# A transformer layer on eight cores: VectorE's order at the head of a slot, a later load of v's weights, and reordered ends

## The edit

At the head of a slot VectorE takes `sums` and the first `scale_values` ahead of `variance`. The load of v's weights waits for the first swap of k (`k_sw[0]`) in place of the first transpose (`h_tr[0]`). In the first slot the copies of the next keys come ahead of the statistics of block 2, and the preparation of the gate's weights (`prep_norm`, `prep_logits` and their partners on VectorE and ScalarE) moves forward. At the end, a feed-forward piece comes ahead of the last statistics on TensorE, and VectorE takes the last norm ahead of the last addition. `TURNS` and `END` follow. No instruction is added or removed.

```diff
--- before.py
+++ after.py
@@ -90,10 +90,10 @@
 
 
 
-TURNS = ("ST", "K0", "K1", "Q0", "Q1", "U0", "U1", "U2", "U3", "V0", "V1", "P0", "P1",
-         "V2", "V3", "R1", "R2", "G", "F0", "F1", "F2", "F3")
+TURNS = ("ST", "K0", "K1", "Q0", "Q1", "U0", "U1", "U2", "R1", "U3", "V0", "V1", "P0",
+         "P1", "V2", "R2", "V3", "G", "F0", "F1", "F2", "F3")
 END = ((NBLK, "ST"), (NBLK, "P0"), (NBLK, "P1"), (NBLK, "G"), (NBLK, "F0"),
-       (NBLK, "F1"), (NBLK + 1, "ST"), (NBLK, "F2"), (NBLK, "F3"), (NBLK + 1, "P0"),
+       (NBLK, "F1"), (NBLK, "F2"), (NBLK + 1, "ST"), (NBLK, "F3"), (NBLK + 1, "P0"),
        (NBLK + 1, "P1"), (NBLK + 1, "G"))
 
 
@@ -402,7 +402,7 @@
         def gpsimd_prog(e):
             e.dma_start(wk[:], dr["wk"].ap()).then_inc(W["wk"], 16)
             e.dma_start(wq[:], dr["wq"].ap()).then_inc(W["wq"], 16)
-            e.wait_ge(h_tr[0], 32)
+            e.wait_ge(k_sw[0], 32)
             e.dma_start(wv[:], dr["wv"].ap()).then_inc(W["wv"], 16)
             e.wait_ge(h_tr[1], 32)
             e.dma_start(wpd[:, :, 0:271],
@@ -704,6 +704,7 @@
             values(0, 1, 0, "U")
             scores(0, 8)
             values(0, 2, 0, "U")
+            prep_norm()
             scores(0, 9)
             values(0, 3, 0, "U")
             scores(0, 10)
@@ -713,11 +714,10 @@
             scores(0, 12)
             values(0, 2)
             scores(0, 13)
+            prep_logits()
+            scores(0, 14)
             values(0, 3)
-            scores(0, 14)
-            prep_norm()
             scores(0, 15)
-            prep_logits()
 
             for t in range(1, NBLK):
                 slot(t)
@@ -732,8 +732,8 @@
             gates(t)
             ffn(t, 0)
             ffn(t, 1)
+            ffn(t, 2)
             statistics(t + 1)
-            ffn(t, 2)
             ffn(t, 3)
             project(t + 1, 0)
             project(t + 1, 1)
@@ -1013,9 +1013,9 @@
                                 op=ALU.add).then_inc(d_y, 1)
 
             def slot(t):
-                variance(t)
                 sums(t)
                 scale_values(t, 0)
+                variance(t)
                 keys(t, 0)
                 scale_values(t, 1)
                 keys(t, 1)
@@ -1051,26 +1051,30 @@
             first_apply(1, 0)
             first_apply(1, 1)
 
+            keys(0, 0)
+            keys(0, 1)
             first_stats(2)
             first_apply(2, 0)
             first_apply(2, 1)
-            keys(0, 0)
-            keys(0, 1)
+            values(0, 0, 0, "U")
+            values(0, 1, 0, "U")
             prep_start()
-            for u in range(4):
-                values(0, u, 0, "U")
-            for u in range(4):
-                values(0, u)
+            values(0, 2, 0, "U")
+            values(0, 3, 0, "U")
             prep_scale()
+            values(0, 0)
+            values(0, 1)
+            values(0, 2)
             prep_weights()
+            values(0, 3)
 
             for t in range(1, NBLK):
                 slot(t)
 
             t = NBLK
-            variance(t)
             sums(t)
             scale_values(t, 0)
+            variance(t)
             scale_values(t, 1)
             scale_values(t, 2)
             scale_values(t, 3)
@@ -1085,11 +1089,11 @@
             gates(t)
             add_ffn(t, 0)
             add_ffn(t, 1)
+            add_ffn(t, 2)
             variance(t + 1)
-            add_ffn(t, 2)
-            add_ffn(t, 3)
             second_norm(t + 1)
             second_scale(t + 1)
+            add_ffn(t, 3)
             logits(t + 1, 0)
             logits(t + 1, 1)
             winner(t + 1)
@@ -1208,9 +1212,9 @@
             queries(0, 0)
             exps(0, 11, 2)
             queries(0, 1)
-            exps(0, 13, 17)
+            exps(0, 13, 7)
             prep()
-            exps(0, 30, 2)
+            exps(0, 20, 12)
 
             for t in range(1, NBLK):
                 exps(t, 0, 4)
```

## The computation

```python
# x: (16, 2048, 1024) f32; 8 heads with 64 columns of q and k and 128 of v
def _L0_attn_ref(x, Mq, Mk, Mv):
    q = (x @ Mq).reshape(B, H, C, K)
    k = (x @ Mk).reshape(B, H, C, K)
    v = (x @ Mv).reshape(B, H, C, -1)
    scores = jnp.einsum('bhik,bhjk->bhij', q, k) * SCALE
    w = jax.nn.softmax(scores, axis=2)       # over the queries i, not over the keys
    out = jnp.einsum('bhij,bhjv->bhiv', w, v)
    return out.reshape(B, C, -1)
x = x + _L0_attn_ref(_layernorm(x), Mq, Mk, Mv)
# _L0_ffn_ref: x @ W.T, plus a gated term of rank 1, 2, 4 or 8: proj = l2norm(x @ Wp.T + bp),
# logits = proj @ l2norm(sim) * exp(temp); the top one's softmax weight times (x @ Wd.T) @ Wu.T
x = x + _L0_ffn_ref(_layernorm(x), W, Wp, bp, sim, temp, Wd0, Wu0, ..., Wd3, Wu3)
```

## Baseline

| | |
|---|---|
| time, median of 3 | 902.42 us (901.58 to 902.47) |
| profiled execution | 902.22 us, span of its slowest core 900.7 us |
| spans of the 8 cores | 897.7 to 900.7 us |
| TensorE | 813.2 us busy (90%), mean granted clock 0.977 on this core |
| ScalarE | 606.6 us (67%) |
| VectorE | 406.1 us (45%) |
| GpSimd | 137.2 us (15%) |
| chain that ended last | TensorE 86%, issue 4%, ScalarE 4%, DMA 3%, VectorE 2% |

### Its profile

One profiled execution on the slowest core, in us unless ns is written; L12 is line 12 of the kernel. 1 busy time (PEld: TensorE's weight loads), 2 busy tenths in 40 slices (PEclk: granted clock), 3 DMA queues, 4 the chain that ended last, 5 costly groups with the idle time before them and its releaser, 6 DMA issues.

```text
span 900.7 us, 16754 instructions; the slowest of 8 cores (897.7 to 900.7 us)
## 1 busy us (share of the span) xinstructions
PE 813.2 (90%) x5193; PEld 441.1 (49%) x5256; DVE 406.1 (45%) x720; ACT 606.6 (67%) x1284; POOL 137.2 (15%) x108
## 2 busy tenths in 40 slices
PE   0489988999999999999999999999999999988886
PEld 0344634464555546464555546464555546443554
DVE  2222425445354645445354545445354544342534
ACT  0168577767777677877777677877777777778411
POOL 0010021121203021121203021121203011121230
PEclk9879898999999999999999999999999999999999
DMA  9996030130312322130322323130312313020202
GB/s 157 192 205 153 12 102 29 33 137 9 118 60 71 107 71 106 27 143 9 118 60 71 106 71 107 28 138 12 118 59 71 107 24 107 1 94 1 94 1 94
DMA packets 48995, 72.52 MB, mean 81 GB/s; under 512 B 36240, under 2 KB 37520, under 8 KB 44304
## 3 DMA queue, kind: packets, MB, share of 16 engines
q1 hardware_dynamic: 46864, 64.28, 23.9%
q0 software_dynamic: 2048, 7.17, 5.0%
HBM read 49.26 MB, written 16.78 MB: 73 GB/s over the span
## 4 chain that ended last, share of the span: by engine, by line
PE 86%; issue 4%; ACT 4%; DMA 3%; DVE 2%; POOL 0%; SPq 0%; ACTq 0%; DVEq 0%; POOLq 0%
PE ps_x L459 14%; PE ps_o L496 13%; PE ps_m L474 12%; PE ps_o L494 12%; PE ps_m L593 12%; PE ps_m L546 7%; PE ps_m L562 6%; PE ps_m L528 4%; ACT s_E L1116 3%; PE ps_m L508 2%; PE ps_m L598 1%; DMA s_ks<-s_kn 1%; PE ps_m L511 1%; DMA s_h1T<-s_h1tok 1%; DMA s_xtok<-xn 1%
## 5 line engine op out<-in xcount | busy, mean ns | idle before, releaser
L1116 ACT ACTIVATE s_E<-ps_x 128x1024 bf16<-128x1024 f32 x512 | 521.1, 1022 | 210.0 <-PE ps_x L461 209.8
L496 PE MATMUL ps_o<-s_E,s_vs 128*128 128x512 bf16 x512 | 195.8, 382 | 24.0 <-ACT s_E L1116 14.1
L494 PE MATMUL ps_o<-s_E,s_vs 128*128 128x512 bf16 x464 | 178.5, 385 | 0.0
L593 PE MATMUL ps_m<-s_h,s_wwt 128*128 128x256 bf16 x960 | 121.5, 273 | 0.0
L474 PE MATMUL ps_m<-s_wv,s_h1T 128*128 128x512 bf16 x497 | 118.1, 379 | 2.3 <-issue 2.2
L459 PE MATMUL ps_x<-s_qn,s_kn 64*128 64x512 bf16 x256 | 100.3, 392 | 13.5 <-DMA s_ks<-s_kn 9.4
L424 POOL TENSOR_TENSOR s_xsq<-s_x 128x1024 bf16<-128x1024 f32 x16 | 30.3, 1894 | 512.3 <-DVE s_x L888 512.3
L494 PEld LDWEIGHTS ps_o<-s_E,s_vs 128*128 128x128 bf16 x512 | 50.0, 98 | 115.2 <-issue 73.6
L459 PE MATMUL ps_x<-s_qn,s_ks 64*128 64x512 bf16 x256 | 98.0, 383 | 8.8 <-ACT s_E L1116 8.8
L593 PEld LDWEIGHTS ps_m<-s_h,s_wwt 128*128 128x128 bf16 x960 | 90.4, 98 | 25.6 <-issue 12.6
L1116 ACT ACTIVATION_READ_ACCUMULATOR s_E<-ps_x 128x1 f32 x512 | 102.4, 200 | 0.0
(11 more groups left out here) (112 smaller groups left out, 818.5 us busy)
## 6 DMA issues: line engine op xcount, KB each, us to landing
s_xtok<-xn SPq DMA_DIRECT2D x32, 512.0 KB, 5.0
s_x<-xt SPq DMA_DIRECT2D x16, 1024.0 KB, 5.1
y<-s_x SPq DMA_DIRECT2D x15, 1024.0 KB, 4.1
s_ks<-s_kn SPq DMA_DIRECT2D x32, 128.0 KB, 2.6
s_wv<-wv POOLq DMA_DIRECT2D x1, 2048.0 KB, 17.2
s_wwt<-wwt POOLq DMA_DIRECT2D x1, 2048.0 KB, 24.6
s_wk<-wk POOLq DMA_DIRECT2D x1, 1024.0 KB, 13.9
s_wq<-wq POOLq DMA_DIRECT2D x1, 1024.0 KB, 19.4
```

The source lines that it names most:

```text
L494: e.matmul(ps_o[:, 0:512], w, et[:, 0:512], start=(i % 16 == 0), stop=(i % 16 == 15))
L496: e.matmul(ps_o[:, 512:1024], w, et[:, 512:1024], start=(i % 16 == 0), stop=(i % 16 == 15)).then_inc(p_o, 1)
L593: e.matmul(out[:, o * 256:(o + 1) * 256], wwt[:, w0:w0 + 128], h2[:, d * 256:(d + 1) * 256], start=(d == 0), stop=False)
L1116: e.activation(etile(g), ps_x[g % 2][:], AF.Exp, bias=0.0, scale=SCALE, accum_out=spart[b % 2][:, i:i + 1]).then_inc(a_e, 1)
```

## Timing with the edit

The kernel now needs 1.5% less time.

The changed kernel takes 889.54 us (887.94 to 889.74) beside 902.05 us for the kernel before (now the median of four executions): a ratio of 0.9853, with a 95% interval of 0.9841 to 0.9865. The gain of 12.5 us is clear and a good half of the 21.5 us that were forecast; the time lies above the range.

What follows compares the result with a forecast made beforehand. TensorE was taken to bound the kernel, busy for 90% of the span. Gains of 14 + 2.5 + 3 + 1 + 2.3 = 22.8 us, less a microsecond for waits elsewhere, gave 880.5 us, between 874 and 888 us.

Steps and rivals of the forecast that it cites:

- who releases the wait: Head of each slot: the scaling behind VectorE's sums, not ScalarE, releases TensorE's first s_vs product; 13 to 14 us gone.
- 2.5 us for the last two: Last slots: the same order has waits of 6.2 us, of which the variance's share is perhaps 2.5 us.
- the last norm: End: projection waits 4.7 us for scaling of s_h; one addition behind it and GpSimd's sums hidden take 2.3 us off.
- the load of v's weights: Start: swap of k lands some 8 us sooner without these weights; next keys wait for their transpose; about 3 us stay.
- the first slot: Earlier copies of k and moved preparation give 1 us net, as block 2's first norm then holds ScalarE back.
- The strongest case against it: Slot wait is ScalarE's and stays; late v's weights hold up first values by over 8 us: about 904 us; slower 0.02.

## Review

### Why the prediction was right in direction and wrong in size

**The main cause.** The kernel became faster because VectorE no longer works through the variance ahead of the sums and the first scaling of v at the head of each slot. With that order alone put into the kernel before, the kernel took 885.69 us beside 901.98 us, a gain of 16.3 us, more than the 12.5 us of the whole change. Before, the variance ran from 396.96 to 398.36 us in one slot, the scaling came behind it, and TensorE stood idle for 1.14 us ahead of its first product with the scaled v; after, the scaling ends 2.1 us before that product and the wait is gone from slots 2 to 15.

**Right: who releases the wait.** The profile put 14.1 us of these waits down to ScalarE's exponentials. The prediction read them as VectorE's, since those exponentials were long done by then, and summed 14 us for the slots and 2.5 us for the last two. On core 1 of the same execution the profile itself names VectorE, for 13.7 us in 11 waits:

```profile
PE ps_o L494 <- DVE s_vs L799: 13.7, 11, 3.2
```

Measured on the chain that ended last: 14.6 us between the gate's first projections of slots 2 and 15, and 3.5 us from slot 15 to slot 16. One reading was off without harm. The prediction placed all 6.2 us of the waits that the profile did put down to VectorE's scaling at the last slots; only one wait of 3.4 us lies there, and 1.1 us of it stayed.

**Right: the last norm.** The prediction took 2.3 us off for the last statistics behind a feed-forward piece and the norm ahead of the last addition. From the projection of slot 16 to that of slot 17 the chain went from 25.76 to 23.57 us, 2.2 us. Most of that is the 1.4 us wait for GpSimd's sums, which is gone; the wait of the last projection for the scaled input (`s_h`) only went from 4.7 to 4.1 us.

**Wrong: the load of v's weights.** The step that failed is this one: without v's weights beside it the swap of k (two transfers that exchange its halves) lands some 8 us sooner, block 1's keys then wait for their transpose, which lands at about 45.2 us as before, and 3 us stay. The swap did land sooner and TensorE's 9 us wait for it went. But the transposes did not keep their time. In the kernel before, the weights had been under way for 10.9 of their 17.2 us when the transposes were issued at 35.83 us; in the changed kernel the weights are issued at 35.45 us and the transposes at 36.89 us, so the weights are under way beside them from the start. The transposes hold SyncE's queue for 13.79 us in place of 6.44, and block 1's keys start at 52.94 us in place of 48.47. That costs 5.3 us when the load is moved alone (907.25 us beside 901.98) and gives 5.1 us when it alone is put back (884.48 beside 889.54). With the load moved behind these transposes they hold the queue for 2.63 us, keys start at 40.31 us and the kernel takes 879.94 us, which shows that it is the transfer beside them. The term was +3 us and measured about -5: 8 of the 9 us that the forecast missed by.

The Trainium skill (DMA: Bandwidth & Descriptors, Queues, rings and completion order) says that each DMA engine takes turns between the queues that have work for it, a packet at a time. The traces agree in so far as a transfer is slower beside another queue's; the turns themselves no run shows. The swap moves 128 KB in each of two transfers, and the second took 11.08 us to land beside the weights before, while after, ahead of them, the median of the two is 2.3 us. Taking turns does not say who loses, though. Here the transposes did: the weights landed 15.4 us after their issue, no later than the 17.2 us of the kernel before.

**Wrong: the first slot.** The prediction gave the early copies of block 1's keys and the moved preparation of the gate's weights 1 us of net gain, and did foresee that ScalarE would be held by block 2's norm. Putting the copies back, with the load already back, took the kernel from 884.48 to 881.59 us: they cost 2.9 us. They save a 2.5 us wait for a copy, but bring a 2.9 us wait for ScalarE, and behind it the granted clock is low for longer. Two cores of one execution of the kernel with only the load put back show the price of such a stretch: core 3, with a granted clock of 0.66 and 0.65 from 56 to 66 us, so at 1.2 GHz for most of it, lost 2.6 us to core 0, which had 1.00 (2.4 GHz) there. What was missing in the sum is that a wait of TensorE may be followed by a slow stretch. The wait itself grew by less than half a microsecond. On the slowest cores the part of full speed that the clock held back, times its length, sums to 4.35 us between 51 and 71 us with the early copies and to 1.7 us with the copies put back, an upper estimate and 2.65 us apart. Together that would make up the 2.9 us, but no run separates the clock from the wait, and why the stretch lasts longer with the early copies stays open. For the moved preparation some 2 us of gain are left by difference (881.59 us with it and the new end beside 885.69 us without, less 2.2 us for the end); it was not tried alone.

**The range.** It reached from 874 to 888 us, and every part of the change was put in as a gain. The strongest case against it joined two things: that the slot wait is ScalarE's and stays, which the order alone refutes with its 16.3 us, and that v's weights arrive late at their own use, where the trace of the changed kernel shows no wait. The loss came one step earlier, from what the same transfer runs beside.

### What to carry to other kernels

When a load is moved to free one transfer, look up what it will now run beside, and ask of that transfer too how long it takes alone and how long in company: here the move freed a swap that cost 9 us and stretched a transpose that mattered more. A wait of about 1 us that returns in every slot is worth more than most repairs at the start, and the engine that the profile names for it should be checked against the times of the work it names. At the start, where TensorE waits often, price a wait with the slow stretch that may follow it. The fastest kernel measured here is the changed one with the load behind those transposes (879.94 us); with the copies put back as well it was not tried.

### What the runs showed of the hardware

SyncE's queue came free of the two DMA transposes only about when the load on GpSimd's queue beside them landed, whether that load was new or two thirds done when they were issued. In all eight cores, before and after, it came free within 0.4 us of the landing of v's weights, and so it did in the four other kernels in which those weights ran beside them: 24.9 + 17.2 = 42.1 us and 35.83 + 6.44 = 42.27 us on core 0 before, 35.5 + 15.4 = 50.9 us and 36.89 + 13.79 = 50.68 us on core 1 after. Across the cores of the changed kernel the pair held the queue for 12.48 to 14.86 us, and without the weights beside it, in the kernel that loads them behind the pair, for 2.58 to 2.63 us. The swap behaved in the same way: beside the weights its second transfer landed at 31.51 + 11.08 = 42.59 us on core 0 before, 0.5 us behind them. Whether the transfers of other queues in general do this to a transpose was not tried.

The granted clock in the start differs between cores of one execution of the same program with nearly the same waits. With only the load put back, two cores waited 2.78 and 2.94 us for ScalarE; from 56 to 61 us the first then had 1.00 and the second 0.66, and by 82 us the second had lost 2.6 us. In that execution the fastest core (0, 877.4 us) had 1.00 from 51 to 81 us, and the two slowest (1 and 7, 883.6 and 883.2 us) had 0.50 from 61 to 66 us.
